# A graph kernel on one core: another order of DVE's steps in round B, and row tables laid out and cleared before layer 0

**Profiler page.** One profiled execution on the slowest core, in us unless ns is written; L12 is line 12 of the kernel. 1 busy time (PEld: TensorE's weight loads), 2 busy tenths in 40 slices (PEclk: granted clock), 3 DMA queues, 4 the chain that ended last, 5 costly groups with the idle time before them and its releaser, 6 DMA issues. The chain is left out here.

```text
span 29325.3 us, 483073 instructions
## 1 busy us (share of the span) xinstructions
PE 19402.7 (66%) x137837; PEld 10971.4 (37%) x137837; DVE 19528.7 (67%) x37328; ACT 10327.0 (35%) x23410; POOL 15975.9 (54%) x18227
## 2 busy tenths in 40 slices
PE   5225777777777777776666466666766666666675
PEld 2212333333333333334565233333333333333333
DVE  7124666666666666667999666666666666666666
ACT  1002333333333333336999322222222222222222
POOL 1754555555555555556777455555555555555554
PEclk6556666666666666667777677777777777777777
DMA  4222222222222222223444111111111111111111
GB/s 126 46 78 100 80 84 84 80 84 83 82 84 82 82 84 80 84 84 90 118 118 118 43 33 31 32 32 33 33 33 32 32 32 33 32 33 32 31 33 31
DMA packets 1355296, 1864.35 MB, mean 64 GB/s; under 512 B 497379, under 2 KB 1137507, under 8 KB 1298789
## 3 DMA queue, kind: packets, MB, share of 16 engines
q1 hardware_dynamic: 835620, 1342.87, 15.2%
q0 software_dynamic: 483776, 469.85, 7.6%
q10 hardware_dynamic: 35842, 50.96, 0.5%
HBM read 1452.58 MB, written 409.77 MB: 64 GB/s over the span
## 5 line engine op out<-in xcount | busy, mean ns | idle before, releaser
L622 POOL DMA_INDIRECT arena<-s_tab,arena x7072 | 6690.5, 946 | 6267.9 <-DMA arena<-rows_d 3667.8
L731 POOL DMA_INDIRECT rows_d<-arena x6656 | 6441.1, 968 | 5126.4 <-issue 5119.1
L1053 PE MATMUL wide<-w,arena 64*128 64x320 f32 x14144 | 3965.5, 584 | 2365.5 <-issue 1270.7
L978 PE MATMUL wide<-w,arena 64*128 64x320 f32 x13312 | 4212.5, 679 | 1767.7 <-DVE arena L1640 1106.2
L1640 DVE TENSOR_TENSOR arena<-wide,arena 128x640 f32<-128x640 f32 x3328 | 2655.4, 819 | 3444.0 <-remote 3077.8
L1758 DVE TENSOR_TENSOR arena<-wide,arena 128x640 f32<-128x640 f32 x3536 | 2826.4, 818 | 2191.9 <-remote 1451.4
L1053 PEld LDWEIGHTS wide<-w,arena 64*128 64x128 f32 x14144 | 1673.6, 229 | 3822.4 <-issue 2984.4
L978 PEld LDWEIGHTS wide<-w,arena 64*128 64x128 f32 x13312 | 1674.5, 259 | 3380.3 <-issue 2714.1
L1767 DVE TENSOR_REDUCE arena<-arena 128x32 f32<-128x640 f32 x3536 | 2783.3, 807 | 5.7 <-issue 5.1
L1649 DVE TENSOR_REDUCE arena<-arena 128x40 f32<-128x640 f32 x3328 | 2693.2, 809 | 0.0
L1039 PEld LDWEIGHTS duo<-ident_sb,arena 128*64 128x64 f32 x14144 | 1774.2, 182 | 1744.0 <-issue 1740.9
(11 more groups left out here) (208 smaller groups left out, 28523.9 us busy)
## 6 DMA issues: line engine op xcount, KB each, us to landing
arena<-rows_d SPq DMA_DIRECT2D x3536, 172.0 KB, 2.3
arena<-in_attr SPq DMA_DIRECT2D x208, 1024.0 KB
arena<-rel SPq DMA_DIRECT2D x208, 1024.0 KB
arena<-in_attr_rows SPq DMA_DIRECT2D x208, 768.0 KB
arena<-s_tab,arena POOLq DMA_INDIRECT x7072
rows_d<-arena POOLq DMA_INDIRECT x6656
rows_d<-zero ACTq DMA_DIRECT2D x198, 172.0 KB, 1.8
side<-arena SPq DMA_DIRECT2D x16, 1040.0 KB
```

The source lines that it names most:

```text
L622: pool.indirect_dma_start(out=dst_, out_offset=None, in_=tab, in_offset=bass.IndirectOffsetOnAxis(ap=idx, axis=0)).then_inc(signal, 16)
L731: pool.indirect_dma_start(out=rows_d[t // 4], out_offset=bass.IndirectOffsetOnAxis(ap=ui[:, s % GPT, t:t + 1], axis=0), in_=M[:, s % GPT, ...
L978: last = pe.matmul(wide[k % 2][:, j, 0:WN], hT[half, s % 2, k * P:(k + 1) * P], w2_sb[0][half, :], start=True, stop=True)
L1053: last = pe.matmul(wide[k % 2][:, j, 0:WN], bhT[half, s % 2, k * P:(k + 1) * P], w2_sb[1][half, :], start=True, stop=True)
```

**Old kernel.**

- median of 3 runs: 29,286.11 us (29,181.47 to 29,368.66)
- profiled execution: own time, span: 29,327.0 us, 29,325.3 us
- busy: PE, DVE, POOL, ACT: 19,402.7 us (66%), 19,528.7 (67%), 15,975.9 (54%), 10,327.0 (35%)
- layer 0, 600 to 2,001 us: PE, DVE, ACT, POOL busy: 387.11, 205.85, 27.57, 964.18 us
- from layer 0 to round A, 2,001 to 2,381 us: PE, DVE, ACT, POOL busy: 3.37, 106.30, 0.53, 2.33 us
- in round B, 20,000 to 23,000 us: PE, DVE, ACT, POOL busy: 2,055.70, 1,997.55, 857.78, 1,567.94 us
- the same stretch: DVE instructions, granted clock: 4,347 (21 a group, so 207 groups of 14.5 us), 0.74
- one group of round B, from 22,001 us: ACT's squares for two tiles (L1331), its step to hot tiles (L1338): 1.33 us, 1.15 us
- multiplications of round B, line L1758: 3,536, four a group: 884 groups

**Reference program.**

```python
h = relu(layernorm(x));  x = x + layer0(h)      # 6,250 nodes of 8x16: W[edge type] @ h[src], summed by dst
h = relu(layernorm(x));  x = x + layer1(h)

# layer1, for every edge; sh = sqrt(3) * edge_vec / |edge_vec|
w = relu(edge_attr @ fc0_w1 + b1) @ fc0_w2 + b2           # 48 -> 48 -> 320 weights for each edge   (round A)
msg = [einsum('ei,eij->ej', h[dst], w[:, :256]), einsum('ei,eij,ec->ejc', h[dst], w[:, 256:], sh)]
node = segment_mean(msg, src);  s0, v0 = norms(node)
w = relu(edge_attr @ fc1_w1 + b1) @ fc1_w2 + b2                                                   # (round B)
msg = einsum('ei,eij->ej', s0[dst], wa) + einsum('eic,ec,eij->ej', v0[dst], sh, wb)
return batch_norm(segment_mean(msg, src))
```

**Patch.** DVE lays the row tables out before layer 0, and PE's count for it moves ahead as well; ACT, which no longer copies layer 0's results (DVE does), clears the rows while layer 0 runs. In round B the step that joins a group's sums and adds them into two bins is cut into three, and its parts are put among the next group's multiplications; the vector projection is cut in two, with the join between them. `DVE_TOO`, the number of one-hot tiles of eight that DVE builds in round B, goes from 6 to 4; ACT builds the others.

```diff
-DVE_TOO = 6
+DVE_TOO = 4
@@ PE: ahead of layer 0 instead of behind it
+            pe.wait_ge(spread_done, 1)
+            ...
@@ ACT: out_copies of layer 0 taken out; the layout is waited for and the rows cleared at once
-            with act.Else():
-                with act.Fori(0, turns) as it:
-                    out_copies(it, False)
-            root(small[:, 1, :], 2, sqrt_out)
-
             act.wait_ge(laid_out, 1)
             ...
             for h in range(2):
                 clear_rows(h, act.value_load(zrow[0:1, h, HB:HB + 1], min_val=0, max_val=(NG + NB) * HALF))
+            root(small[:, 1, :], 2, sqrt_out)
@@ DVE: layer 0 moved behind the layout of the rows, and in it
                     dve.wait_ge(R.joined, g + 1)
+                    dve.tensor_copy(out0[:, s, 0, :], banks[s % 2][:, 0:L0]).then_inc(R.out_ready, 1)
                     dve.wait_ge(R.S_built, g + 1)
@@ DVE, round B
-                def prepare(g, s, it):
+                def vectors(g, s, it):
                     dve.wait_ge(R.gathered[s], 16 * TPG * it + 16 * TPG)
                     tt(vtmp, ...).then_inc(R.vec, 1)
+
+                def project(g, s):
                     dve.wait_ge(R.vec, 2 * g + 1)
                     red(bxg[:, s, :, 28:32], vtmp, AX, ALU.add).then_inc(R.vec, 1)
-                    dve.wait_ge(R.vec, 2 * g + 2)
@@ multiply
+                    if k == 0:
+                        dve.wait_ge(R.vec, 2 * g + 2)
@@
-                def add(g, s):
+                def join(g, s):
                     dve.wait_ge(R.summed, g + 1)
                     wait_past(dve, R.added, 2 * g)
                     red(bnew..., pair..., AX, ALU.add).then_inc(R.joined, 1)
-                    dve.wait_ge(R.joined, g + 1)
-                    for h in range(2):
-                        at = dve.value_load(bin_sb[0:1, bass.ds(g + h * 8 * P, 1)], min_val=0, max_val=NB - 1)
-                        if h:
-                            dve.wait_ge(R.added, 2 * g + 1)
-                        own = into[:, bass.ds(at * (4 * NS), 4 * NS)]
-                        tt(own, own, bnew[:, h, :], ALU.add).then_inc(R.added, 1)
+
+                def bin_of(g, h):
+                    return dve.value_load(bin_sb[0:1, bass.ds(g + h * 8 * P, 1)], min_val=0, max_val=NB - 1)
+
+                def add(g, h, at):
+                    if h == 0:
+                        dve.wait_ge(R.joined, g + 1)
+                    else:
+                        dve.wait_ge(R.added, 2 * g + 1)
+                    own = into[:, bass.ds(at * (4 * NS), 4 * NS)]
+                    tt(own, own, bnew[:, h, :], ALU.add).then_inc(R.added, 1)
@@ body of round B
-                        prepare(g, s, it)
+                        vectors(g, s, it)
+                        if ready:
+                            join(g - 2, (s - 2) % GPT)
+                        project(g, s)
                         if not f:
                             rest0(g - 1, before)
                         multiply(g, s, 0, f)
+                        at0 = bin_of(g - 2, 0) if ready else None
                         multiply(g, s, 1, f)
+                        at1 = bin_of(g - 2, 1) if ready else None
+                        if ready:
+                            add(g - 2, 0, at0)
                         reduce_(g, s, 0, first and s < 2)
+                        if ready:
+                            add(g - 2, 1, at1)
                         ...
                         dve.sem_inc(R.rows_free, 1)
-                        if not (first and s < 2):
-                            add(g - 2, (s - 2) % GPT)
```

More of the change, by code:

```diff
@@ L889, in _ @@
             count_bins(PIECES - 1, True)
+            pe.wait_ge(spread_done, 1)
+            half = TPG * HB // 2
+            for i in range(2):
+                pe.matmul(wide[0][:, i, 0:half], ones[0:TPG * LO, :], spread[0:TPG * LO, i * half:(i + 1) * half],
+                          start=True, stop=True).then_inc(count_done, 1)
             pe.wait_ge(bound_out, 1)
@@ L927, in _ @@
                     sum0_window(it)
[L929 to L933, removed]
             def edges():
@@ L1146, in _ @@
                     z_leave(q * ZEACH + (ZFIRST + j))
[L1148 to L1167, removed]
-                with act.Fori(0, turns) as it:
-                    out_copies(it, True)
-            with act.Else():
-                with act.Fori(0, turns) as it:
-                    out_copies(it, False)
-            root(small[:, 1, :], 2, sqrt_out)
             act.wait_ge(laid_out, 1)
@@ L1519, in _ @@
             dve.sem_inc(R.inputs_free, GPT)
[L1520 to L1560, removed]
-                    dve.wait_ge(R.joined, g + 1)
-                    dve.wait_ge(R.S_built, g + 1)
-                    dve.sem_inc(R.x_free, 1)
-                    dve.sem_inc(R.inputs_free, 1)
@@ L1566, in _ @@
[L1566 to L1571, removed]
             dve.wait_ge(hot_used, PIECES)
@@ L1611, in _, with layer0_wide @@
             dve.sem_inc(laid_out, 1)
+            turns = dve.value_load(last_turn_sb[0:1, 0:1], min_val=2, max_val=TURNS - 1) + 1
+            def layer0_wide(it):
+                for s in range(GPT):
+                    g = it * GPT + s
+                    dve.wait_ge(R.ld_rest[s], R.rest * it + R.rest)
+                    for t in range(TPG):
+                        last = ts(S0[:, s % 2, t * P:(t + 1) * P], rowb0[:, s, t * P:(t + 1) * P],
+                                  sd0[:, s, t:t + 1], None, ALU.is_equal)
+                    last.then_inc(R.S_built, 1)
+                    ts(tmp0, sd0[:, s, TPG:2 * TPG], -1.0, spare0[:, 0:1], ALU.mult, ALU.add).then_inc(R.step, 1)
+                    dve.wait_ge(R.joined, g + 1)
+                    dve.wait_ge(R.out_free, g + 1)
+                    for b in range(3):
+                        n = min(3, TPG - 3 * b)
+                        last = dve.tensor_copy(out0[:, s, 3 * b:3 * b + n, :],
+                                               banks[b][:, 0:n * (L0 + 1)].rearrange("p (t c) -> p t c", c=L0 + 1)[:, :, 0:L0])
+                    last.then_inc(R.out_ready, 1)
+                    dve.wait_ge(R.step, 3 * g + 1)
+                    for b in range(3):
+                        n = min(3, TPG - 3 * b)
+                        last = dve.scalar_tensor_tensor(
+                            out=tmp0[:, 3 * b:3 * b + n],
+                            in0=banks[b][:, 0:n * (L0 + 1)].rearrange("p (t c) -> p t c", c=L0 + 1)[:, :, L0],
+                            scalar=code_sb[:, 1:2], in1=tmp0[:, 3 * b:3 * b + n], op0=ALU.is_gt, op1=ALU.mult)
+                    last.then_inc(R.step, 1)
+                    dve.wait_ge(R.step, 3 * g + 2)
+                    tt(ui0[:, s, :], tmp0, sd0[:, s, TPG:2 * TPG], ALU.add).then_inc(R.step, 1)
+                    dve.wait_ge(R.step, 3 * g + 3)
+                    dve.sem_inc(R.idx_ready, 1)
+                    dve.sem_inc(R.x_free, 1)
+                    dve.sem_inc(R.inputs_free, 1)
@@ new lines, in layer0_window @@
+            def layer0_window(it):
+                for s in range(GPT):
+                    g = it * GPT + s
+                    first = first0[:, bass.ds(g, 1)]
+                    dve.wait_ge(R.ld_rest[s], 16 * it + 16)
+                    tt(rel0, sd0[:, s, TPG:2 * TPG], first.broadcast_to([P, TPG]), ALU.subtract).then_inc(R.step, 1)
+                    dve.wait_ge(R.out_free, g + 1)
+                    tt(ui0[:, s, 0:1], first, spare0[:, 2:3], ALU.add).then_inc(R.idx_ready, 1)
+                    dve.wait_ge(R.step, g + 1)
+                    for t in range(TPG):
+                        last = ts(S0[:, s % 2, t * P:(t + 1) * P], columns_sb, rel0[:, t:t + 1], None, ALU.is_equal)
+                    last.then_inc(R.S_built, 1)
+                    dve.wait_ge(R.joined, g + 1)
+                    dve.tensor_copy(out0[:, s, 0, :], banks[s % 2][:, 0:L0]).then_inc(R.out_ready, 1)
+                    dve.wait_ge(R.S_built, g + 1)
+                    dve.sem_inc(R.x_free, 1)
+                    dve.sem_inc(R.inputs_free, 1)
@@ L1613, in _ @@
+            with dve.If(dve.value_load(any_wide[0:1, 0:1], min_val=0, max_val=1) > 0):
+                with dve.Fori(0, turns) as it:
+                    layer0_wide(it)
+            with dve.Else():
+                with dve.Fori(0, turns) as it:
+                    layer0_window(it)
             dve.wait_ge(y_in, 16 * REPL)
@@ L1803, in body @@
                         f = first and s == 0
+                        ready = not (first and s < 2)
                         before = (s - 1) % GPT
-                        prepare(g, s, it)
+                        vectors(g, s, it)
+                        if ready:
+                            join(g - 2, (s - 2) % GPT)
+                        project(g, s)
                         if not f:
@@ L1831, in back @@
                 rest1(end, GPT - 1)
-                add(end - 1, GPT - 2)
-                add(end, GPT - 1)
```

(4 more changed lines are left out.)

**Forecast.** No engine was taken as full in round B; DVE's fixed order cost time, with PE as the brake. Savings of 1.35 ms and 0.195 ms gave 29.29 - 1.55 = 27.75 ms (27,750 us), range 27,050 to 28,500 us.

**Outcome.** Run time went up by 6.6%.

| | before | after |
|---|---|---|
| median of 8 runs each | 29,261.12 us (29,181.47 to 29,368.66) | 31,191.81 us (31,178.37 to 31,214.71) |
| ratio, 95% interval | | 1.066 (1.0641 to 1.0679) |
| span of the profiled execution | 29,325.3 us | 31,183.3 us |
| DVE's first step of round A | 2,380.0 us | 2,161.4 us |
| round B, first to last gather | 16,382 to 29,194 us | 16,164 to 31,056 us |

The kernel is 6.6% slower. Round A begins 219 us earlier, and round B takes 14,892 us in place of 12,812, which is 2,080 us more: 2,080 - 219 is the 1,858 us between the spans to within 3 us. So the loss is all in round B.

A forecast was written before the change was run, and what follows sets the result against it.

The forecast's parts named there:

- The clears: Between layer 0 and round A: issuing ACT's 198 clears during layer 0 nearly closes DVE's 236.58 us gap, net 195 us less.
- the 40 us set against the gap of 236.58: Around layer 0: estimated cost of the earlier layout chain, DVE's extra copy and the clears' writes beside the gathers.
- DVE's idle time: Round B: covering the additions' waits gives at most 1.38 ms, moving comparisons off DVE 0.54 ms, together 1.92 ms.
- 70% of DVE's saving: Round B: of the 1.92 ms that DVE could give, 1.35 ms was taken as saved time.
- PE as the brake: Round B: PE waits only 1.04 ms for DVE's multiplications; its other idle time would shrink only partly with DVE earlier.
- ACT's slack: Round B: ACT waits 3.9 us at a time for the last reduction, so 2.5 us more one-hot work fits mostly.
- The strongest opposite: Round B: ACT's cast and relu come 1.3 us later per group, cancelling the reordering; clears slow layer 0; 29.3 ms, within 1%: 0.08.

**Why the prediction was wrong.**

The main cause: in round B PE's results come late when two groups' indirect gathers on POOL follow one another without a pause, and the change took the pause away. In one such run of sixteen gathers, weights whose matmuls stand in PE's rows until 22,065.73 us reached DVE at 22,080.26, 3 us after the last gather. POOL needs 9.7 us for a group's eight gathers. Before, DVE needed 11.6 us for a group that nothing held up, so POOL stood still for about 2 us between groups. With DVE's group at 9.2 us POOL takes the next group after 0.3 us, PE's results are held up through the second group's gathers, DVE and ACT wait for PE, no rows are given back, and POOL then stands idle for some 13 us: two groups in some 33 us, 16.8 us each in place of 14.5. Three runs show it, two of them by making POOL slower: with two fills of a tile ahead of each group's gathers the changed kernel took 27,765 us, 0.972 of the time of the kernel before on that chip, the kernel before with these fills and nothing of the change took 0.981 of its own time, and with half of the gathers left out of the changed kernel a group took 9.6 us.

Point by point:

- The clears. The prediction had 195 us net from issuing them during layer 0. Measured: DVE's idle time before round A is 226 us shorter and round A begins 219 us earlier. Right; of the 40 us set against the gap of 236.58 some 18 were needed.
- DVE's idle time. It said that up to 1.38 ms of waits around the additions and 0.54 ms of comparisons could leave DVE. They did leave: the additions' waits fell from 1,186.6 to 25.2 us in an 11 ms window, and a group of DVE that nothing held up went from 11.6 to 9.2 us, which over 884 groups is 2.1 ms, near the forecast 1.92.
- The step that failed is the next one: it took 70% of DVE's saving as saved time, with PE as the brake whose idle time without a releaser "would shrink only partly". PE was rightly named, but its idle time was taken for something that an earlier DVE could only shorten. It depends on POOL's gathers, and it grew by more than DVE saved: round B took 2,080 us more, where 1,350 us less were forecast. POOL was not named at all; its busy share was 54%, and it was the one that waited. The rows to read were POOL's waits, 3,024.3 us for rows from 17,000 to 28,000 us, and the stretches of single matmuls on PE, which lie where POOL gathers.
- ACT. The prediction held that 2.5 us more one-hot work fits into ACT's slack. In the changed kernel with two fills ahead of the gathers ACT has that work, and a group takes as long as in the kernel before with two fills, 13.2 us; with half of the gathers it takes 9.6 us: it fits. Yet those tiles alone, put into the kernel before, cost most of all (1.079 of the time before): they shorten a group of DVE that nothing holds up to 10.9 us, and with it POOL's pause to 1.3 us.
- The strongest opposite was named as ACT's longer turn delaying its cast and relu, with 29.3 ms. The direction was the right one to fear, and the mechanism the wrong one. The relu does wait longer, 4,526.9 us, but for PE.

What remains open is why the gathers hold up PE, and whether it is POOL's issuing of them or the transfers. In PE's rows single matmuls come at steps of about 0.7 us with no releaser, which looks like instructions that arrive late. The Trainium skill (Runtime: NRT & Kernel Launch, Instruction fetch mechanics) says that a sequencer fetches its instructions with a DMA queue of its own, and that the cost of crossing from one block of them to the next is mostly hidden. The trace speaks against that fetch as the cause. The page of the kernel after lists two queues of the kind instruction, for the whole execution:

```profile
q8 instruction: 24, 0.39, 0.0%
q14 instruction: 35, 0.28, 0.0%
```

Their packets lie where one stage follows another. Between 16,324 and 31,062 us, nearly all of round B, there is none, and from 17,000 to 31,000 us the view of the DMAs has two other queues alone:

```profile
q1 hardware_dynamic: 238985, 292.41, 7.4%
q0 software_dynamic: 212352, 95.56, 6.7%
```

Also, the late weights belong to matmuls that stand in PE's rows before the slow steps begin. A kernel with fewer instructions on PE was not tried. The length of pause needed is not a fixed number either: 100 of 109 pauses of 1.5 to 1.9 us were followed by a long stall (POOL idle for over 7 us), but so were 29 of 83 pauses of 2.4 to 3.2 us in the kernel before, and only 5 of 882 in the changed kernel with one fill, where no pause was under 1.97 us.

**What to carry to other kernels.**

Before an engine off the path is made faster, look at what its speed paces: here DVE's slowness spaced out POOL's gathers, and the spacing was worth more than the time it cost. When one engine's rows show single instructions at even steps with no releaser, lay the other engines' timelines beside them and see who is busy without a break exactly then, and read when its results are there from the engines that wait for them. To test such a suspicion, slow the suspect down: if the whole gets faster, theories in which the suspect does not matter are out.

**What was not expected of the hardware.**

- PE's results come late while another engine gathers, in matmuls that read nothing of the rows being gathered just then: in one stretch weights came over 14 us after the row of their matmuls had ended, and six 128x48 matmuls were spread over 12 us during a run of gathers, where 32 take 0.98 us otherwise.
- A small difference in the pause decides: after less than 1.9 us the long stall comes in over nine of ten cases; after 1.9 us and more it comes in 1 of 100 with the order and the clears alone, though in 15 of 100 in the kernel before. So one kernel, with the order and the clears alone, ran at 12.7 us a group in some stretches and at 16.7 in others, and its runs spread from 29,186 to 29,479 us where those of the change lie within 36 us.
- One fill or two gave the same time, 27,732 and 27,765 us on two chips, 13.1 and 13.2 us a group. With two fills that is POOL's own time; with one it is more than POOL's 11.8 us, and the rest is waiting for PE. It is no floor: with the order and the clears alone a group took 12.7 us in some stretches.
